# Balanced assignment of tokens to experts: seven loop rounds written out as straight code, each with its own wait for its keys

### Which function is being tuned?

```python
def balanced_assignment(scores):          # scores: (4096, 8)
    T, E = scores.shape
    C = T // E                            # 512
    taken = jnp.zeros((T,), dtype=bool)
    parts = []
    for e in range(E):
        s = jnp.where(taken, -jnp.inf, scores[:, e])
        _, idx = jax.lax.top_k(s, C)
        parts.append(idx)
        taken = taken.at[idx].set(True)
    return jnp.concatenate(parts)
...
norm = layer_norm(feat, ln_g, ln_b)
scores = norm @ centroids.T
sort_by_expert = balanced_assignment(scores)
routed = feat[sort_by_expert].reshape(E, C, D)
```

### What does the change do?

Both hardware loops are written out: seven copies of the round on VectorE and on TensorE, with constants where the loop's register stood. VectorE waits for the two loads of expert e just ahead of round e, and no longer for all loads ahead of round 0. The round itself (`assign`), the loads and their order are untouched.

```diff
@@ -811,7 +811,7 @@
 
             inputs_in(pe, "moe", "moe_w1")
 
-            with pe.Fori(0, NE - 1) as e:
+            for e in range(NE - 1):
                 for n in range(COUNTS):
                     pe.wait_ge(count_in, COUNTS * e + (n + 1))
                     if n < COUNTS - 1:
@@ -1547,7 +1547,6 @@
             inputs_in(dve, "moe")
             for e in range(NE - 1):
                 dve.wait_ge(key_in[e], 16 * 2)
-            with dve.Fori(0, NE - 1) as e:
                 assign(e)
```

### What did one profiled run look like?

One profiled execution on the slowest core, in us unless ns is written; L12 is line 12 of the kernel. 1 busy time (PEld: TensorE's weight loads), 2 busy tenths in 40 slices (PEclk: granted clock), 3 DMA queues, 4 the chain that ended last, 5 costly groups with the idle time before them and its releaser, 6 DMA issues.

```text
span 1189.2 us, 15845 instructions
## 1 busy us (share of the span) xinstructions
PE 738.1 (62%) x3989; PEld 488.0 (41%) x3989; DVE 795.5 (67%) x2282; ACT 536.9 (45%) x1169; POOL 625.9 (53%) x646
## 2 busy tenths in 40 slices
PE   2559999999777400000159846776678467888780
PEld 1124544545445300000127634554434157777770
DVE  2799989889843338888820077999945975444445
ACT  3347676677455500000014316777645334444444
POOL 1799999999943400000057632444421237777770
PEclk9779999999988555555559969999889569999996
DMA  3876565564310150000051120000010001111117
GB/s 101 212 160 141 128 154 113 133 148 97 94 44 18 36 132 0 0 0 0 0 179 54 48 75 1 1 0 1 1 45 28 1 18 49 49 49 49 49 50 220
DMA packets 68283, 79.54 MB, mean 67 GB/s; under 512 B 7520, under 2 KB 42720, under 8 KB 68224
## 3 DMA queue, kind: packets, MB, share of 16 engines
q1 hardware_dynamic: 61568, 65.21, 22.3%
q0 software_dynamic: 6656, 13.64, 3.7%
HBM read 31.71 MB, written 13.57 MB: 38 GB/s over the span
## 4 chain that ended last, share of the span: by engine, by line
issue 30%; PE 28%; POOL 18%; DVE 13%; ACT 7%; DMA 4%; SPq 0%; DVEq 0%; POOLq 0%; ACTq 0%
POOL top_d L1951 5%; POOL x_rows L1941 5%; DVE hid L1640 4%; PE ps L754 4%; PE ps L710 3%; PE ps L939 3%; PE ps L853 3%; PE ps L720 2%; PE ps L870 2%; PE ps L698 2%; DVE hid L1739 2%; POOL decays L1847 2%; POOL arena L1838 2%; DMA x_rows<-y_d,decays 1%; POOL norm_rs L1826 1%
## 5 line engine op out<-in xcount | busy, mean ns | idle before, releaser
L818 PE MATMUL ps<-digits,count 128*128 128x16 f16 x56 | 10.9, 194 | 141.0 <-DVE xT L1504 141.0
L1884 POOL TENSOR_TENSOR xT<-dispatch,decays 128x512 f16<-128x512 f32 x2 | 2.0, 1046 | 183.0 <-DVE decays L1565 183.0
L1941 POOL DMA_INDIRECT x_rows<-y_d,decays x72 | 77.6, 1078 | 30.8 <-issue 21.6
L1918 POOL TENSOR_TENSOR hid<-hid 128x512 f32<-128x512 f32 (+3 forms) x48 | 47.9, 997 | 78.1 <-DVE hid L1640 52.3
L1640 DVE RECIPROCAL hid<-hid 128x512 f32<-128x512 f32 (+3 forms) x32 | 83.1, 2619 | 7.8 <-ACT hid L1193 7.5
L1838 POOL TENSOR_TENSOR arena<-moe_w,k_slots 128x512 f32<-128x512 f32 x64 | 81.4, 1272 | 12.5 <-DMA moe_w<-v_sb 12.5
L1951 POOL DMA_INDIRECT top_d<-x_rows,decays x72 | 71.4, 992 | 28.7 <-issue 18.9
L1357 DVE TENSOR_TENSOR_SCAN decay_rows<-ps,decay_rows,arena 128x512 f32<-128x512 f32 x64 | 81.0, 1268 | 4.4 <-POOL arena L1838 4.4
L1245 ACT ACTIVATE hid<-ps,k_slots 128x128 f32<-128x128 f32 x288 | 81.7, 373 | 2.7 <-PE ps L998 2.7
L1847 POOL TENSOR_TENSOR arena<-decay_rows,q_quads 128x512 f32<-128x512 f32 x64 | 81.0, 1272 | 2.9 <-DVE decay_rows L1357 2.6
L1136 ACT ACTIVATE xT<-xT 128x512 f16<-128x512 f16 x2 | 1.2, 620 | 178.9 <-POOL xT L1884 178.9
(11 more groups left out here) (283 smaller groups left out, 2107.2 us busy)
## 6 DMA issues: line engine op xcount, KB each, us to landing
moe_w<-v_sb SPq DMA_DIRECT2D x128, 256.0 KB, 4.9
X<-in_L_attn_x_dram SPq DMA_DIRECT2D x4, 512.0 KB, 6.0
moe_w<-in_L_ffn_w_dram SPq DMA_DIRECT2D x8, 256.0 KB, 4.8
moe_w<-in_L_ffn_w_dram SPq DMA_DIRECT2D x1, 2048.0 KB, 9.1
tokens_d<-xn SPq DMA_DIRECT2D x8, 256.0 KB, 2.3
decay_rows<-in_L_ffn_W_dram SPq DMA_DIRECT2D x1, 2048.0 KB, 10.3
R<-moe_d SPq DMA_DIRECT2D x4, 512.0 KB, 6.2
y_d<-xn SPq DMA_DIRECT2D x8, 256.0 KB, 2.3
```

What stands on the lines that cost most here:

```text
L1918: nc.gpsimd.tensor_tensor(w_sb[:, i % 2, 0:n], gelu_sb[:, i % 2, 0:n], recip_sb[:, i % 2, 0:n], ALU.mult).then_inc(w_ok, 1)
L1941: nc.gpsimd.indirect_dma_start(out=block_x[:, b % 4, :], out_offset=None, in_=y_d, in_offset=bass.IndirectOffsetOnAxis(ap=token_of[:, b:b ...
```

### What were the times without the change?

| | us |
|---|---|
| median of 3 runs | 1192.77 (1192.19 to 1193.67) |
| profiled execution, its own time | 1191.26 |
| profiled execution, span of the profile | 1189.2 |

### What did the forecast say?

VectorE was taken to bound the kernel where the change acts; 12.1 us from the earlier start of round 0 and 4.0 us of loop cost sum to 16.1 us saved, giving 1176.7 us, range 1173.5 to 1181.5.

### Did it help?

New time over old: 0.9837, so faster.

The changed kernel takes 1174.36 us (median of 4 runs, 1171.27 to 1175.55) against 1193.07 us before (median of 4, 1192.19 to 1193.67). The ratio is 0.9837, 95% interval 0.9819 to 0.9855: faster by 18.7 us in the medians, by 17.3 to 21.6 us by the interval.

A forecast was written before the change was run, and what follows sets the result against it.

The forecast's parts named there:

- Nothing else runs there: From the keys' arrival to the seventh round's end VectorE works alone but for TensorE's counts; a microsecond saved leaves the end.
- The loads are served in order: Wait ahead of round 0: delay grows along the queue from about 4 us, so the second load lands 12.1 us earlier.
- The later pairs are never waited for: Ahead of the later rounds: key pairs land 2 us apart against rounds of 21 us, so VectorE never waits for them.
- The loop's cost: VectorE's seven rounds: six back edges at 0.55 us and about 0.1 us a round taking up counts, together 4.0 us.
- The way to the other side: VectorE's rounds: 2.5 us fetch stall each (17.5 us), first pair landing 8.1 us after issue, giving 1197.7 us; slower 0.02.

### Why was the prediction right, and where a term of it missed?

**The main cause.** The changed kernel is faster because VectorE, which alone carries this stretch, starts round 0 when the first expert's two loads have landed instead of after all fourteen (12.1 us), and because its seven rounds no longer pay for a hardware loop (6.5 us). The parts were also run apart. With straight code but all keys awaited first, the rounds took 138.72 us against 145.09 before and 138.63 changed, and the wait for keys was back in full. With only round 0 straight after its own keys and the rest in the loop, the start came 6.86 us after the key store's issue against 19.05 before and 6.91 changed, and the rounds took 145.13 us, as long as in the full loop; why that loop's rounds run 0.1 us longer than those of before is open. The start of the one and the rounds of the other add to 12.19 + 6.37 = 18.6 us, as the two parts do in the changed kernel; the medians differ by 18.7 us.

**Nothing else runs there, so what is saved reaches the end: right.** From the end of the rounds to the first gather it is 17.04 us before and 17.03 after, and the 18.6 us saved up to there are found again in the medians (18.7 us, interval 17.3 to 21.6).

**The loads are served in order, so the first pair lands about 4 us after its issue, 12.1 us before the start of before: right, 12.14 us.** The step drew it from the spread of the times to landing (median about 6 us, maximum 8.1 us) under a single queue. The kernel before shows it already: its first pair landed at most 3.9 us after issue, at 427.3, and the seven pairs landed in the order of their issue, about 2 us apart. In the changed kernel VectorE started 4.04 us after the second load's issue, when six loads had yet to be issued. The Trainium skill, "DMA: Bandwidth & Descriptors", section "Two DMAs through the same engine are not ordered", says that descriptors in one queue of one DMA engine start in order but are pipelined, so that an earlier one need not have finished writing when a later one completes, and that only the completion count says that data has landed. The landings in order agree with the first half; the kernel waits on each pair's own count, so no run here tests the second.

**The later pairs are never waited for: right.** No wait on a load stands ahead of rounds 1 to 6 in the changed kernel.

**The loop's cost is 4.0 us, six jumps of 0.55 us and 0.1 us a round: too small, it is 6.46 us.** This is the term that was mis-sized. The 4.0 us were all that the list of waits shows, and that list leaves the shortest gaps out. Each round is shorter by about 0.95 us (20.73 against 19.78), and only 0.5 of it stands at the seam between two rounds. The rest is spread in crumbs over the round, each where the count of a wait was worked out in a register (at L1530 the place of the keys too): from L1529 to the comparison at L1520 0.84 us became 0.72, from L1534 to L1520 0.90 became 0.79, from L1524 to L1530 0.22 became 0.12, and each of six other comparisons came 0.02 us sooner. That sums to 0.44 us a round. Two rows of before and, behind them, the same two of after show one such crumb:

```profile
448.94 0.75 DVE L1534 SCALAR_TENSOR_TENSOR hid<-hid,cols 128x512 f32<-128x512 f32 x1
449.84 0.23 DVE L1520 TENSOR_SCALAR_CACHE_REDUCE holds<-ps,cols 128x16 f32<-128x16 f32 x1
```

```profile
433.86 0.75 DVE L1534 SCALAR_TENSOR_TENSOR hid<-hid,cols 128x512 f32<-128x512 f32 x1
434.64 0.23 DVE L1520 TENSOR_SCALAR_CACHE_REDUCE holds<-ps,cols 128x16 f32<-128x16 f32 x1
```

Seven rounds of 0.44 us are 3.1 us, six seams at 0.5 us 3.0 us and the way out of the loop 0.2 us: 6.3 of the 6.46 us, the rest being the rounding of so many small steps. Stray stalls stand on both sides and cancel: 0.25 us in round 0 of before, 0.23 us over two rounds of after. Of the crumbs the forecast had taken only the first, at 0.1 us. With two rounds in each pass of the loop the gap between rounds within a pass was 0.16 us, and 0.55 to 0.61 us at the jumps back: about 0.4 us of a seam is the jump itself, and the 0.1 us left over the 0.03 us of straight code goes with the register operations.

The Trainium skill, "Advanced Engine Details and Errata", section "Control Flow Timing", puts a compare-and-branch at about 108 ns. VectorE's sequencer rows of the kernel before show 50 to 76 ns for it, and 0.17 us with the register operations around it; the measurement decides, and the gap of about 0.5 us that VectorE shows at a jump is longer than either.

**TensorE's loop costs nothing.** The forecast gave it no term of its own, and that holds: with the loop put back on TensorE alone the rounds took 138.70 us and the kernel 1171.77 us, ratio 0.9844 against 0.9837 for the full change. TensorE is busy for 12.2 of the 138.6 us of these rounds, waits for VectorE's counts in the rest, and turns its loop within that time. So half of the change, TensorE's, brought nothing.

**The way to the other side, a stall of 2.5 us a round for code, with the first pair landing only 8.1 us after its issue: did not come.** The size of 2.5 us was taken from VectorE's first operation of the whole program, 2.6 us into the profile, so it had never been a measure of what straight code costs in the middle of a run. (The 8.6 us of early start left in this way was a slip too: a second load issued at 423.4 that lands 8.1 us later leaves 8.1 us before 439.6, and its time would be 1198.2 us.)

What fetching costs can be seen. In the straight rounds the profile has five transfers of 8 KB of instructions on queue q14, where the looped rounds have one, and the longest irregularity in a straight round is about 0.25 us, once (a round of 20.03 us among rounds of 19.8, with straight code and all keys awaited first). Such a stall stands in round 0 of the kernel before and in round 2 of that straight kernel, and about 1 us after each, one transfer of instructions starts. Each fence gives the stalled operation and then the queue of the instructions in a short window behind it, 454.1 to 454.6 in the kernel before and 492.2 to 492.9 in the straight one (packets, MB, share of 16 engines):

```profile
453.53 0.08 DVE L1520 DVE_READ_ACCUMULATOR holds<-ps,cols 128x1 f32 x1 [0.18 <-issue]
...
q14 instruction: 1, 0.01, 4.0%
```

```profile
491.64 0.08 DVE L1520 DVE_READ_ACCUMULATOR holds<-ps,cols 128x1 f32 x1 [0.16 <-issue]
...
q14 instruction: 1, 0.01, 4.6%
```

In the changed kernel two of the five transfers follow such a stall, of 0.15 and 0.08 us by the lengths of the rounds; the other three follow none. In the six profiles of this case such a stall stands nine times, each time with a transfer about 1 us behind it. That the two are one event is read from this alone, and no run takes them apart. None of the transfers fell in the time of the key loads, so how code comes beside a busy DMA queue was not put to the test. The Trainium skill, "Runtime: NRT & Kernel Launch", section "Instruction fetch mechanics", says that code is fetched ahead in sequence and mostly hidden; the trace agrees, with about 0.23 us of stalls in 138.63 us of straight rounds.

The time of 1174.36 us is 2.3 us below the 1176.7 forecast, and the 2.5 us that the loop term lacked account for it.

### What carries over to other kernels?

Where several loads feed a chain of rounds, wait for each round's own load just ahead of it: what the first round waits for then is one pair and not the queue (6.9 us against 19.05 here). Before writing a loop out, ask which engine sets the pace in it. There, a loop whose waits count from a register costs the jump and a little at many waits, here near 1 us in a round of 20.7; on an engine that stands waiting anyway it costs nothing. And size such a cost from the distance of equal operations in a looped and a straight stretch, since a list of waits shows only the larger gaps.

### What did the runs show of the hardware?

- A register addition on VectorE's sequencer takes 40 ns, with one for nearly every wait in the loop, 48 a round or 1.9 us. Most of it is hidden behind the operations that run meanwhile; what shows inside a round is about 0.44 us.
- At the jump back of a loop VectorE stands 0.53 to 0.61 us, against 0.03 us between straight rounds and 0.16 us between two rounds in one pass. The sequencer's own rows name 0.17 us of it. What the rest is, no row shows, and it is left open.
- A round ran at its usual pace (19.77 us against 19.8 for others) while the DMA engines wrote the keys of later rounds into the same two tiles.
- Seven straight rounds of 138.63 us came with five 8 KB transfers of instructions against one in the looped rounds. A transfer showed as a stall of VectorE of 0.08 to 0.3 us about 1 us ahead of it, or not at all. The looped kernel has one as well, 0.25 us in its first pass.
